# The tail of a gated recurrent kernel: one factor moved to ScalarE, two sums to GpSimd

## The diff under test

The third signed factor is computed by ScalarE, behind its load of the SiLU table, and no longer by VectorE between the two `received` products. These two now follow each other directly, ahead of `turn`. Of the three sums, the first two go to GpSimd behind its update; the last stays on VectorE. Each sum has a semaphore of its own. Ahead of the first output product there are 9 light transposes where there were 11.

```diff
+        s_add = [sem(f"sum_{i}_done") for i in range(3)]
...
+        def summed(q, E, m, a, b, piece):
+            q.wait_ge(s_xo, 16)
+            q.wait_ge(s_z, piece + 1)
+            E.tensor_tensor(gate[:, m, a:b], gate[:, m, a:b], x_own[:, m, a:b], ALU.add).then_inc(s_add[piece], 1)
...
# sync
-            sp.wait_ge(s_add, 1)
+            sp.wait_ge(s_add[0], 1)
             sp.dma_start(out_chunks[0], gate[:, 0, :]).then_inc(s_out, 16)
             for h in range(2):
-                sp.wait_ge(s_add, 2 + h)
+                sp.wait_ge(s_add[1 + h], 1)
                 sp.dma_start(out_chunks[1, :, h * HALF:(h + 1) * HALF], gate[:, 1, h * HALF:(h + 1) * HALF]
                              ).then_inc(s_out, 16)
...
# gpsimd
             update(pool, G, 2, 1)
+            summed(pool, G, 0, 0, TN, 0)
+            summed(pool, G, 1, 0, HALF, 1)
...
# scalar
             tanh_logit(2)
             S.preload_act_table(ACT.Silu)
+            signed_factor(2)
             silu(0)
             silu(1)
...
# vector
             received(0)
-            signed_factor(2)
             received(1)
             turn(dve, V, 2)
             update(dve, V, 2, 0)
             gated(0, 0, TN, OUT_BANKS[0], 1)
-            summed(0, 0, TN, 1)
             gated(1, 0, HALF, OUT_BANKS[1], 2)
-            summed(1, 0, HALF, 2)
             gated(1, HALF, TN, OUT_BANKS[2], 3)
-            summed(1, HALF, TN, 3)
+            summed(dve, V, 1, HALF, TN, 2)
...
# tensor
-            light(11, OUT_BANKS[0])
+            light(9, OUT_BANKS[0])
             out_product(0, 0, 0, TN, OUT_BANKS[0])
```

More of the change, by code:

```diff
@@ L271, in rwkv_coupled_ffn @@
         s_z = sem("gated_done")
-        s_add = sem("sum_done")
         s_out = sem("out_stored")
@@ L1052, in gated @@
                 V.tensor_tensor(gate[:, m, a:b], ps[:, bank, a:b], gate[:, m, a:b], ALU.mult).then_inc(s_z, 1)
[L1054 to L1057, removed]
             own_stats(0)
```

## What the kernel has to compute

```python
x = L0_attn_x                                 # 4096 tokens x 256 channels, float32
xn = layernorm(x)
s = attn(xn)            # k, v, r projections, a scan over the tokens, then @ Wo.T
out = xn
for _ in range(3):
    tf = sigmoid(gelu(gelu(gelu(out @ w1 + b1) @ w2 + b2) @ w3 + b3) @ w4 + b4)
    coupling = 0.1 + adaptive_range * (0.7 * gf + 0.3 * tf - 0.5) * 2.0   # gf: of the mean over tokens
    out = out + coupling * twist(out)
g = silu(out)
return x + s * g
```

## Where the time went without the edit

| | |
|---|---|
| time, median of 3 runs | 108.5 us (108.47 to 108.52) |
| the profiled execution's own time | 108.61 us |
| its span (slowest core; all: 105.8 to 106.7) | 106.7 us |
| PE busy | 99.3 us (93%) |
| DVE busy | 90.8 us (85%) |
| ACT busy | 81.1 us (76%) |
| POOL busy | 47.7 us (45%) |
| chain that ended last | PE 67%, DVE 16%, issue 12%, ACT 2%, POOL 1% |

### Profiler output for the unedited kernel

How to read it: one execution, slowest core, us unless ns; L and a number is a source line. 1 busy time by engine, 2 the same in 40 slices (tenths; PEclk the granted TensorE clock), 3 DMA queues, 4 the chain that set the end, 5 groups by cost and what they waited for, 6 DMA issues and landing times.

```text
span 106.7 us, 1481 instructions; the slowest of 8 cores (105.8 to 106.7 us)
## 1 busy us (share of the span) xinstructions
PE 99.3 (93%) x357; PEld 53.8 (50%) x357; DVE 90.8 (85%) x231; ACT 81.1 (76%) x144; POOL 47.7 (45%) x66
## 2 busy tenths in 40 slices
PE   3999899999999999999999999999999999999900
PEld 3999466555556545564534444434444444456600
DVE  0480998999989999998863999998999999999781
ACT  3130957498998999989934999989999999977220
POOL 3249007499699149963080017017290099000510
PEclk9999999999999999999999999999999999999999
DMA  1889998994000000000000000000000000005013
GB/s 4 271 215 308 293 301 179 310 324 139 5 0 0 0 3 0 0 0 0 3 6 0 0 0 0 0 0 0 0 0 0 0 0 0 0 6 193 6 54 143
DMA packets 6792, 7.37 MB, mean 69 GB/s; under 512 B 816, under 2 KB 5632, under 8 KB 6784
## 3 DMA queue, kind: packets, MB, share of 16 engines
q1 hardware_dynamic: 6608, 7.24, 22.1%
q10 hardware_dynamic: 176, 0.04, 0.4%
HBM read 6.76 MB, written 0.52 MB: 68 GB/s over the span
## 4 chain that ended last, share of the span: by engine, by line
PE 67%; DVE 16%; issue 12%; ACT 2%; POOL 1%; DVEq 0%; POOLq 0%; ACTq 0%
PE ps L1231 41%; PE ps L1192 7%; PE ps L1225 6%; DVE weight L1006 4%; PE ps L1264 3%; PE ps L1278 3%; DVE prev_v L1019 2%; PE ps L1198 2%; DVE h L1052 1%; DVE turned L364 1%; PE ps L1291 1%; PE ps L1284 1%; DVE prev_v L1047 1%; DVE prev_v L1036 1%; DVE prev_v L1031 1%
## 5 line engine op out<-in xcount | busy, mean ns | idle before, releaser
L1231 PE MATMUL ps<-mixed,w_kvr 128*128 128x512 f32 x72 | 33.0, 594 | 0.0
L1231 PE MATMUL ps<-x_all,w_kvr 128*128 128x512 f32 x64 | 28.7, 595 | 0.0
L1231 PEld LDWEIGHTS ps<-x_all,w_kvr 128*128 128x128 f32 x64 | 11.9, 190 | 14.6 <-issue 14.0
L1231 PEld LDWEIGHTS ps<-mixed,w_kvr 128*128 128x128 f32 x72 | 12.7, 190 | 11.5 <-issue 11.5
L825 DVE BATCH_NORM_STATS2 stats<-x_all 128x6 f32<-128x256 f32 x32 | 11.8, 411 | 4.2 <-DMA x_all<-x 4.2
L498 POOL TENSOR_SCALAR xn_stage<-x_all,neg_mean,rstd 128x256 f32<-128x256 f32 x24 | 13.0, 554 | 2.5 <-issue 1.1
L586 ACT ACTIVATE weight<-ps,one_minus 128x512 f32<-128x512 f32 x14 | 9.5, 687 | 1.7 <-PE ps L1225 1.7
L894 DVE SCALAR_TENSOR_TENSOR mixed<-ps,vecs,weight 128x512 f32<-128x512 f32 x14 | 10.3, 746 | 0.3 <-ACT weight L586 0.3
L369 POOL TENSOR_TENSOR state<-state,turned 128x512 f32<-128x512 f32 x3 | 5.2, 1746 | 11.7 <-DVE turned L364 11.7
L659 ACT ACTIVATE weight<-weight,neg_o 128x512 f32<-128x512 f32 x14 | 10.0, 716 | 0.1
L591 ACT ACTIVATE prev_v<-ps,one_minus 128x512 f32<-128x512 f32 x14 | 9.5, 686 | 0.5 <-PE ps L1225 0.5
(11 more groups left out here) (146 smaller groups left out, 171.5 us busy)
## 6 DMA issues: line engine op xcount, KB each, us to landing
x_all<-x SPq DMA_DIRECT2D x7, 512.0 KB, 11.8
x_all<-x SPq DMA_DIRECT2D x2, 256.0 KB, 3.6
x_all<-x_own_t SPq DMA_DIRECT2D x1, 512.0 KB, 4.0
w_c<-cn_w SPq DMA_DIRECT2D x1, 256.0 KB, 5.0
w_kvr<-wk_t SPq DMA_DIRECT2D x1, 256.0 KB, 7.9
w_kvr<-wv_t SPq DMA_DIRECT2D x1, 256.0 KB, 9.0
r_tanh<-distance_in SPq DMA_DIRECT2D x1, 256.0 KB, 9.0
w_kvr<-wr_t SPq DMA_DIRECT2D x1, 256.0 KB, 5.9
```

Of the source, the lines that this page charges most:

```text
L1231: last = mm(ps[:, pair + m, :], w[:, k, m * P:(m + 1) * P], src[:, k, :], start=(k == 0), stop=(k == M - 1))
```

## Expected

TensorE no longer sets the end; the chain third turn, update, SiLU, product, sum, store does. With the last issue 1.0 us later, 108.5 + 1.0 = 109.5 us, range 108.9 to 110.1.

## Timing with the edit

Run time went up by 1.1%.

The changed kernel takes 1.0107 times the time before (95% interval 1.0084 to 1.0130), which on 108.52 us is 109.7 us. Four of its runs took 109.42 to 109.96 us. A fifth took 126.77 us, with the cores of one die at a granted clock of 0.83, and is left out of the ratio, as is one of 126.72 us of the kernel with the other order of stores further down. The forecast was 109.5 us, range 108.9 to 110.1.

What follows compares the result with a forecast made beforehand.

Steps and rivals of the forecast that it cites:

- The turn would start later, by 0.78 us: Third turn on VectorE: waits for ScalarE's factor behind the SiLU table load, starting at about 99.47 us instead of 98.69.
- The 0.45 us saved on VectorE, the earlier second received product and the two light transposes fewer buy nothing: Ahead of the turn: VectorE's savings stand ahead of a wait, so they and the fewer transposes gain nothing.
- VectorE's shorter tail pays the late turn back on its own side: VectorE's tail: without two sums between, its products and one sum finish by about 104.6 us, as before.
- But GpSimd's sums and the stores behind them take that away: last issue 0.7 to 1.4 us later, say 1.0: Kernel's end: GpSimd's sums end at 104.7 to 105.4 us; SyncE's last store issues behind them, at 105.3 to 106.0.
- the forecast 1.2 to 1.8: Tail on GpSimd: time in us for its sum of 512 elements, starting at about 102.8 us.
- the forecast 0.6 to 0.9: Tail on GpSimd: time in us for its half sum, following its sum of 512 elements.
- the forecast of 1.0: Last store's issue on SyncE: 1.0 us later than about 104.6 us, from a range of 0.7 to 1.4.
- the row of two stores in 1.20 us: SyncE's stores at the end: basis for issuing the last store about 0.6 us behind GpSimd's last sum.
- The way to the other side, a tail on GpSimd so quick that the time falls to 108.1 us: Tail: GpSimd at its fastest, second SiLU half a microsecond earlier, VectorE alone sets the end; faster by over 0.2%: 7%.

## Looking back

### Why the prediction was right, and where its sizes were off

The change made the kernel slower, by a ratio of 1.0107, and the main cause is one place in ScalarE's order: the third factor stands behind the load of the SiLU table, and VectorE's turn waits for it. With the factor alone moved there (sums left on VectorE) the kernel was 0.84% slower; with the factor moved ahead of the load and the rest of the change kept, it was level with the kernel before (ratio 1.0003, 0.9987 to 1.0018), and the turn came 1.22 us earlier.

**The turn would start later, by 0.78 us.** Right in mechanism, 0.13 short in size. In the timeline VectorE idles 1.30 us ahead of the turn for the factor, and from the start of the logits' tanh, ScalarE's last work ahead of the load, to the turn it takes 2.85 us in place of 1.94, so 0.91. The mis-sized term is the factor itself: it was priced at 0.71 us from another activation of 512 elements, and took 0.81; the rest is the gaps of 0.01 us ahead of it and 0.04 behind it, which were put at nothing. The kernel before makes its first factor on ScalarE with the very same form, and that row was there to be read:

```profile
L636 ACT ACTIVATE signed<-tanh_l,alpha,scales x1: 813/813/813, 59.9 to 59.9; 128x512 f32<-128x512 f32 x1
```

The difference is in the operands. The changed kernel's groups of ScalarE, all of 512 elements read from SBUF (busy us, mean ns of one):

```profile
L624 ACT ACTIVATE h<-hidden,vecs 128x512 f32<-128x512 f32 x4 | 2.7, 714 | 0.0
...
L643 ACT ACTIVATE signed<-tanh_l,alpha,scales 128x512 f32<-128x512 f32 x2 | 1.6, 814 | 0.0
...
L702 ACT ACTIVATE h<-state 128x512 f32<-128x512 f32 x2 | 1.3, 629 | 2.5 <-DVE state L369 2.0 <-POOL state L369 0.5
```

With no per-partition operand 629 ns, with one (a bias) 714, with two (scale and bias) 814. The three are different functions (SiLU, GELU, Identity), but the function does not make the step: the tanh alone, which reads PSUM, shows it too, without such an operand (`r_tanh`) and with one (`tanh_l`):

```profile
L697 ACT ACTIVATE r_tanh<-ps 128x512 f32<-128x512 f32 x2 | 1.2, 590 | 0.1
L637 ACT ACTIVATE tanh_l<-ps,halves 128x512 f32<-128x512 f32 x3 | 2.1, 691 | 3.1 <-PE ps L1291 3.1
```

The Trainium skill, "ScalarE: Activation LUTs", What ACT_TABLE_LOAD costs, puts each such operand at about 93 ns; the trace agrees, with steps of 85 to 101 ns. The same section counts a drain of about 1.38 us on top of a load of 1283 ns. The load's length agrees (1.28 us), but no such drain shows here: the tanh ended at 97.56 us, the load started at 97.59 and the factor at 98.88, so the switch cost 1.32 us, and the measurement decides. The factor needs no table of its own, but activations that do start just as soon: a GELU at 64.95 us behind a load from 63.65 us.

**The 0.45 us saved on VectorE, the earlier second received product and the two light transposes fewer buy nothing.** Right. Both products were done at 98.42 us and the wait began there; the output products start 1.10 us after the tanh, before 1.11. TensorE's granted clock is 1.00 in both profiles up to 106 us.

**VectorE's shorter tail pays the late turn back on its own side.** Right. Its last sum is done 5.05 us after the turn in place of 5.85, so its end is 0.11 us later than before for a turn 0.91 later.

**But GpSimd's sums and the stores behind them take that away: last issue 0.7 to 1.4 us later, say 1.0.** Right in mechanism. Counted from the tanh, the last issue starts 1.09 us later and ends 1.19 us later, as it took 0.44 us itself in place of 0.33. The two sums, from the view of their line (ns min/median/max):

```profile
L399 POOL TENSOR_TENSOR h<-h,x_all x2: 931/1099/1267, 103.2 to 104.4; 128x512 f32<-128x512 f32 x1, 128x256 f32<-128x256 f32 x1
L399 DVE TENSOR_TENSOR h<-h,x_all x1: 425/425/425, 104.4 to 104.4; 128x256 f32<-128x256 f32 x1
```

The sum of 512 elements took 1.27 us, inside the forecast 1.2 to 1.8, and against VectorE's 0.69 for the same sum in the kernel before. The half took 0.93, just past the forecast 0.6 to 0.9, which is more than half of 1.27. It started at 104.44 us, 0.08 after VectorE's own half sum had started; from that sum's end at 104.78 it ran another 0.59 us. The Trainium skill, "SBUF — State Buffer", SBUF: two separate sides, says that a VectorE operation with two SBUF inputs and a GpSimd operation that reads SBUF take turns on a shared pair of ports, whole instruction by whole instruction. The trace fits in the main: 0.34 us of waiting and 0.59 of work, the latter near half of 1.27. The whole sum ran beside VectorE's products, which read one input from PSUM, and shows no such wait. GpSimd's updates of 512 elements fit too: in the kernel before one took 2.19 us with 1.06 of it beside a VectorE product of two SBUF inputs, the last 1.78 us with 0.64 of it beside VectorE's own update, which leaves about 1.1 each, and with no such neighbour they took 1.09 to 1.27. One thing does not fit: VectorE's half sum started at 104.36 us, about 0.1 before GpSimd's first sum had ended, and took no longer than before (0.43). No run here separated this from another cause.

The loss behind the turn is not that GpSimd is late: its last sum is done 0.22 us sooner after the turn than VectorE's last sum used to be. It is that the last two stores both wait for that sum, so that their two issues, 0.82 us together, stand behind it in place of one of 0.33. With the factor put back on VectorE and the sums left on GpSimd, the last issue ended 0.26 us later than in the kernel before (0.22 won, 0.49 lost). With the last two stores of the changed kernel exchanged, VectorE's piece first, the last issue ended 0.39 us earlier, but the stores landed 0.27 us later behind it, and the kernel still took 1.0093 of the time before.

In size, the forecast of 1.0 was near in part by luck, as its errors have opposite signs. Counted from the tanh, GpSimd's first sum started 0.29 us later than forecast: 0.13 is the turn's, and 0.14 the time from the end of VectorE's product to the start of the sum, which was put at nothing. The two sums together took 2.15 us where the middle of the forecast was 2.25. And the row of two stores in 1.20 us (103.71 to 104.91 us in the kernel before) was taken as 0.6 us each, though it spans the wait between them: each issue is 0.33 to 0.34 us. Behind GpSimd's last sum the last issue started after 0.42 us, not 0.6. One sum of the forecast is also off in itself: from 102.8 us, 1.8 to 2.7 us of sums end at 104.6 to 105.5, where it has 104.7 to 105.4.

**The way to the other side, a tail on GpSimd so quick that the time falls to 108.1 us.** It did not happen. With the sums alone on GpSimd the kernel was 0.25% slower (0.14 to 0.37%), the issue of its last store ended 0.26 us later, and GpSimd's update took 1.78 us as before. In the whole change GpSimd's last sum is done 0.58 us after VectorE's.

### What to carry to other kernels

Hand-ordered activations around a table load are not interchangeable: a short one that another engine waits for belongs ahead of the load if it does not need the new table, so that the load runs under that engine's work. When work is moved between engines at the end of a kernel, look at what waits for the last piece: here the last sum came 0.22 us sooner after the turn although GpSimd took about 1.8 times as long for the same sum, and the kernel still lost, as two stores stood behind that sum in place of one. Price an instruction by a row of its own form and operands, and read a group's busy time in a timeline as a stretch that can hold waits.

### What the runs showed of the hardware

- A per-partition scale or bias of a ScalarE activation costs 85 to 101 ns each at 512 elements (629, 714 and 814 ns reading SBUF; 590 and 691 ns for a tanh reading PSUM).
- A load of ScalarE's table costs its 1.28 us and little more: where nothing else is waited for, the next activation starts 0.01 to 0.02 us behind it, and the load itself 0.02 to 0.03 us behind the activation ahead.
- Three stores whose issues start within 0.9 us of each other, with another piece last, landed later in the one execution profiled: 2.1 to 2.3 us from issue for the halves on the slowest core, in place of 1.8 with the issues spread over 1.3 us.
